# First layer of the first unit: sums two to a bank, weight tiles copied to PSUM for VectorE's subtraction

### What is the reference?

```python
linear_out = relu(x @ w_wide + b_wide)
h = x
for w, b in ((w0, b0), (w1, b1), (w2, b2), (w3, b3)):   # outputs 1024, 1024, 512, 256
    h = relu(h @ w + b)
return sigmoid(h @ w4 + b4 + linear_out)
```

### What was edited?

In unit 0 the first layer's eight sums lie two to a bank in banks 0 to 3. For each of its 13 weight tiles ScalarE, after the cast, copies `w_in` in two halves into two of banks 4 to 7, and VectorE subtracts from there, in two instructions of 512 columns where there were four of 256 from SBUF. The other layers of unit 0 use banks shifted by four, and unit 1 begins with the banks that are free first. Unit 0's first layer takes its sums in the order of `SHARED_ORDER`, tile by tile, in place of the split order of the first two tiles; relu waits for both sums of a bank. The first four sums of the second layer wait for no relu.

```diff
...
 XS = 2
 HS = 4
 HELD = 11
+SHARED_ORDER = (0, 2, 1, 3, 4, 6, 5, 7)
 PIECES = 4
 PIECE = 256
 ST1, ST2 = KT0, KT0 + M0
...
         logit = sb("logit", [1, UNIT])
         prob = sb("prob", [1, UNIT])
         bank = [ctx.enter_context(nc.psum_tensor(f"bank{m}", [P, 512], F32)) for m in range(8)]
-        LINEAR, LOGIT, LAST_LOGIT = bank[6], bank[5], bank[7]
+        LAST_LOGIT = bank[7]
         banks = (range(8), range(8), range(4), (4, 5))
+        LINEAR, LOGIT = 6, 5
 
         params_here, cat_here, cat_rest = sem("params_here"), sem("cat_here"), sem("cat_rest")
         w3_here, wn_here = sem("w3_here"), sem("wn_here")
...
 
         block = ctx.enter_context(nc.Block())
 
+        def home(u, b):
+
+            return bank[(b + 4) % 8 if u == 0 else b]
+
+        def sums(u, n, layer, m):
+
+            if u == 0 and layer == 0:
+                return bank[m // 4 * 2 + m % 2][:, m // 2 % 2 * n:(m // 2 % 2 + 1) * n]
+            return (bank[m] if layer == 0 else home(u, banks[layer][m]))[:, 0:n]
+
+        def place(u, layer, m):
+
+            return SHARED_ORDER.index(m | 2) if u == 0 and layer == 0 else m
+
         def wait(eng, s, value):
 
             if value > 0:
...
                     wait(eng, terms_split, u)
             else:
                 eng.wait_ge(h_split, HALVED * u + t + 1 - HS)
+
+        def copied(kt, half):
+
+            return bank[4 + kt % 2 * 2 + half]
 
         def raw(ap):
 
...
                 if STREAM * u + kt >= WS:
                     wait_used(act, *earlier(u, kt))
                 nc.scalar.copy(w_h[:, s, :], w_in[:, s, :]).then_inc(w_hi, 1)
+                if u == 0 and kt < ST1:
+                    wait(act, w_split, kt - 1)
+                    for half in range(2):
+                        of = slice(half * D0 // 2, (half + 1) * D0 // 2)
+                        nc.scalar.copy(copied(kt, half)[:], w_in[:, s, of]).then_inc(w_copied, 1)
 
             def split_x(u, n, q):
 
...
                 count = len(banks[layer])
 
                 def relu(m):
-                    act.wait_ge(summed, TILES * u + t0 + m + 1)
+                    act.wait_ge(summed, TILES * u + t0 + place(u, layer, m) + 1)
                     wait_slot(act, u, t0 + m, m)
-                    nc.scalar.activation(h_f[:, m % HS, 0:n], bank[banks[layer][m]][:, 0:n], ACT.Relu,
+                    nc.scalar.activation(h_f[:, m % HS, 0:n], sums(u, n, layer, m), ACT.Relu,
                                          bias=par[:, t0 + m:t0 + m + 1]).then_inc(relu_done[0], 1)
 
                 def hi(m):
...
                 dve.wait_ge(w_hi, kt + 1)
                 if kt >= WS:
                     dve.wait_ge(lo_stored[s], 16 * loads(0, kt - WS))
-                for piece in range(PIECES):
-                    of = slice(piece * PIECE, (piece + 1) * PIECE)
-                    last = nc.vector.tensor_tensor(w_l[:, s, of], w_in[:, s, of], raw(w_h[:, s, of]), ALU.subtract)
+                if kt < ST1:
+                    for half in range(2):
+                        of = slice(half * D0 // 2, (half + 1) * D0 // 2)
+                        dve.wait_ge(w_copied, 2 * kt + half + 1)
+                        last = nc.vector.tensor_tensor(w_l[:, s, of], copied(kt, half)[:], raw(w_h[:, s, of]), ALU.subtract)
+                else:
+                    for piece in range(PIECES):
+                        of = slice(piece * PIECE, (piece + 1) * PIECE)
+                        last = nc.vector.tensor_tensor(w_l[:, s, of], w_in[:, s, of], raw(w_h[:, s, of]), ALU.subtract)
                 last.then_inc(w_split, 1)
 
             def halves(n):
...
                 t0 = FIRST[layer]
 
                 def relu(m):
-                    dve.wait_ge(summed, TILES * u + t0 + m + 1)
+                    dve.wait_ge(summed, TILES * u + t0 + place(u, layer, m) + 1)
                     wait_slot(dve, u, t0 + m, m)
-                    nc.vector.tensor_scalar(h_f[:, m % HS, 0:n], bank[banks[layer][m]][:, 0:n], par[:, t0 + m:t0 + m + 1], 0.0,
+                    nc.vector.tensor_scalar(h_f[:, m % HS, 0:n], sums(u, n, layer, m), par[:, t0 + m:t0 + m + 1], 0.0,
                                             ALU.add, ALU.max).then_inc(relu_done[1], 1)
 
                 def split(m):
...
                     pe.wait_ge(w_hi, STREAM * u + kt + 1)
                     pe.wait_ge(lo_here[s], 32 * lo_loads(u, kt))
 
-            def products(dst, wh, wl, m, xh, xl, stop):
+            def products(dst, wh, wl, m, xh, xl, stop, shared=False):
 
                 cols = m if isinstance(m, slice) else slice(m * P, (m + 1) * P)
-                nc.tensor.matmul(dst, wh[:, cols], xh, start=False, stop=False)
-                nc.tensor.matmul(dst, wh[:, cols], xl, start=False, stop=False)
-                return nc.tensor.matmul(dst, wl[:, cols], xh, start=False, stop=stop)
-
-            def first_tile(u, t, sums, freed, wh, wl, xh, xl):
+                nc.tensor.matmul(dst, wh[:, cols], xh, start=False, stop=False, skip_group_check=shared)
+                nc.tensor.matmul(dst, wh[:, cols], xl, start=False, stop=False, skip_group_check=shared)
+                return nc.tensor.matmul(dst, wl[:, cols], xh, start=False, stop=stop, skip_group_check=shared)
+
+            def first_tile(u, n, t, layer, freed, wh, wl, xh, xl):
 
                 pe.wait_ge(h_hi, HALVED * u + t + 1)
-                for m, dst in enumerate(sums):
-                    cols = slice(m * P, (m + 1) * P)
-                    wait_relu(pe, u, freed + m)
+                for m in range(len(banks[layer])):
+                    cols, dst = slice(m * P, (m + 1) * P), sums(u, n, layer, m)
+                    if u > 0 or layer != 1:
+                        wait_relu(pe, u, freed + m)
+                    elif m >= 4:
+                        wait_relu(pe, u, freed + (2, 3, 6, 7)[m - 4])
                     nc.tensor.matmul(dst, wh[:, cols], xh, start=True, stop=False)
                     nc.tensor.matmul(dst, wl[:, cols], xh, start=False, stop=False)
                     if m == 1:
                         pe.wait_ge(h_split, HALVED * u + t + 1)
-                        nc.tensor.matmul(sums[0], wh[:, 0:P], xl, start=False, stop=False)
+                        nc.tensor.matmul(sums(u, n, layer, 0), wh[:, 0:P], xl, start=False, stop=False)
                     if m >= 1:
                         last = nc.tensor.matmul(dst, wh[:, cols], xl, start=False, stop=False)
                 return last
...
 
                 s, xs, b, stop = slot(u, kt), kt // 2 % XS, kt % 2, kt == KT0 - 1
                 for m in tiles:
-                    last = products(bank[m][:, 0:n], w_h[:, s, :], w_l[:, s, :], m, x_h[:, xs, b, 0:n], x_l[:, xs, b, 0:n], stop)
+                    last = products(sums(u, n, 0, m), w_h[:, s, :], w_l[:, s, :], m, x_h[:, xs, b, 0:n], x_l[:, xs, b, 0:n], stop, u == 0)
                     if stop:
                         last.then_inc(summed, 1)
                 return last
 
             def numerical(u, n, m):
 
-                nc.tensor.matmul(bank[m][:, 0:n], num_w[:, m * P:(m + 1) * P], num_x[:, 0:n], start=True, stop=False)
-
-            early, fifth, late = (0, 1, 2, 3, 7), (4,), (5, 6)
+                nc.tensor.matmul(sums(u, n, 0, m), num_w[:, m * P:(m + 1) * P], num_x[:, 0:n], start=u > 0 or m // 2 % 2 == 0, stop=False,
+                                 skip_group_check=u == 0)
+
+            def early(u):
+
+                return (4, 5, 6, 7, 3) if u == 1 else (0, 1, 2, 3, 7)
+
+            def fifth(u):
+
+                return (0,) if u == 1 else (4,)
+
+            def late(u):
+
+                return (1, 2) if u == 1 else (5, 6)
 
             def begin(u, n):
 
                 pe.wait_ge(num_split, u + 1)
-                if u > 0:
-                    for t in (FIRST[3] - 2, FIRST[3] - 1):
-                        wait_relu(pe, u - 1, t)
-                for m in early:
+                for t in (FIRST[3] - 2, FIRST[3] - 1):
+                    wait_relu(pe, u - 1, t)
+                for m in early(u):
                     numerical(u, n, m)
                 pe.wait_ge(x_split, KT0 * u + 1)
                 wait_w(u, 0)
-                input_tile(u, n, 0, early)
+                input_tile(u, n, 0, early(u))
 
             def last_logits(u, n):
 
...
 
             def unit(u, n, n_next):
 
-                for m in fifth:
-                    numerical(u, n, m)
-                input_tile(u, n, 0, fifth)
-                pe.wait_ge(x_split, KT0 * u + 2)
-                wait_w(u, 1)
-                input_tile(u, n, 1, early + fifth)
-                wait(pe, logits_read, u)
-                for m in late:
-                    numerical(u, n, m)
-                input_tile(u, n, 0, late).then_inc(w_used, 1)
-                input_tile(u, n, 1, late).then_inc(w_used, 1)
-                for kt in range(2, KT0):
+                if u == 0:
+                    pe.wait_ge(num_split, 1)
```

(46 more changed lines are left out.)

### Where does the old version spend its time?

How to read it: one execution, slowest core, us unless ns; L and a number is a source line. 1 busy time by engine, 2 the same in 40 slices (tenths; PEclk the granted TensorE clock), 3 DMA queues, 4 the chain that set the end, 5 groups by cost and what they waited for, 6 DMA issues and landing times.

```text
span 641.2 us, 8881 instructions
## 1 busy us (share of the span) xinstructions
PE 595.7 (93%) x3184; PEld 529.7 (83%) x3184; DVE 267.0 (42%) x626; ACT 259.5 (40%) x394; POOL 410.3 (64%) x423
## 2 busy tenths in 40 slices
PE   0195999999999999899999999999999999999998
PEld 0195999999999999799998888888887888888885
DVE  7455679633434542253163331362254334050223
ACT  4132456634736432164254230462434232261323
POOL 6777777777777777777777777777777774000000
PEclk9998899999999999999999999999999999999999
DMA  8749399989999677867775577777675576555500
GB/s 254 250 129 383 74 386 368 353 288 343 331 303 320 220 241 245 251 208 242 235 245 186 164 222 222 226 220 223 222 223 155 168 221 215 193 196 197 196 34 0
DMA packets 83113, 146.78 MB, mean 229 GB/s; under 512 B 14667, under 2 KB 15445, under 8 KB 83070
## 3 DMA queue, kind: packets, MB, share of 16 engines
q1 hardware_dynamic: 69604, 132.52, 60.4%
q0 software_dynamic: 13312, 13.66, 10.0%
q10 hardware_dynamic: 154, 0.04, 0.0%
HBM read 133.05 MB, written 13.12 MB: 228 GB/s over the span
## 4 chain that ended last, share of the span: by engine, by line
PE 58%; POOL 31%; issue 10%; DMA 1%; DVE 0%; ACT 0%; DVEq 0%
POOL rows L263 31%; PE bank L588 17%; PE bank L589 17%; PE bank L590 17%; PE bank L599 1%; PE bank L598 1%; PE bank L604 1%; DMA rows<-emb,idx 1%; PE bank L618 1%; DMA par<-params 0%; PE bank L602 0%; PE bank L643 0%; DVE x_l L455 0%; ACT prob L376 0%; PE bank L700 0%
## 5 line engine op out<-in xcount | busy, mean ns | idle before, releaser
L263 POOL DMA_INDIRECT rows<-emb,idx x416 | 408.7, 982 | 128.3 <-issue 126.5
L277 ACT CAST w_h<-w_in 128x1024 fp32r<-128x1024 f32 x125 | 128.9, 1048 | 185.8 <-DMA w_in<-w0e 67.0
L588 PE MATMUL bank<-x_h,w_h 128*128 128x512 f32 (+3 forms) x520 | 182.3, 351 | 11.1 <-DVE x_l L455 10.9
L589 PE MATMUL bank<-x_l,w_h 128*128 128x512 f32 (+3 forms) x520 | 181.7, 349 | 0.0
L590 PE MATMUL bank<-x_h,w_l 128*128 128x512 f32 (+3 forms) x520 | 181.6, 349 | 0.0
L588 PEld LDWEIGHTS bank<-x_h,w_h 128*128 128x128 f32 x520 | 99.4, 191 | 22.0 <-DVE x_l L455 11.9
L588 PE MATMUL bank<-even_h,w_h 128*128 128x512 f32 (+3 forms) x310 | 107.9, 348 | 0.4 <-DVE w_l L420 0.3
L590 PE MATMUL bank<-even_h,w_l 128*128 128x512 f32 (+3 forms) x310 | 107.6, 347 | 0.0
L589 PE MATMUL bank<-even_l,w_h 128*128 128x512 f32 (+3 forms) x310 | 107.6, 347 | 0.0
L590 PEld LDWEIGHTS bank<-x_h,w_l 128*128 128x128 f32 x520 | 99.3, 191 | 9.8
L589 PEld LDWEIGHTS bank<-x_l,w_h 128*128 128x128 f32 x520 | 99.3, 191 | 9.5
(11 more groups left out here) (78 smaller groups left out, 474.1 us busy)
## 6 DMA issues: line engine op xcount, KB each, us to landing
w_l<-lo_kept SPq DMA_DIRECT2D x200, 256.0 KB, 3.3
w_in<-w0e SPq DMA_DIRECT2D x130, 256.0 KB, 4.7
w_in<-w SPq DMA_DIRECT2D x120, 256.0 KB, 4.5
lo_kept<-w_l SPq DMA_DIRECT2D x25, 512.0 KB, 6.2
rows<-emb,idx POOLq DMA_INDIRECT x416, 4.0
h_f<-w SPq DMA_DIRECT2D x1, 512.0 KB, 4.7
h_f<-w0n SPq DMA_DIRECT2D x1, 308.0 KB
num_in<-num_t SPq DMA_DIRECT2D x2, 90.0 KB, 3.8
```

What stands on the lines that cost most here:

```text
L263: pool.indirect_dma_start(rows[q][:, c, :], None, emb, bass.IndirectOffsetOnAxis(ap=idx[:, at:at + 1], axis=0)).then_inc(rows_here[q], 16)
L277: nc.scalar.copy(w_h[:, s, :], w_in[:, s, :]).then_inc(w_hi, 1)
L588: nc.tensor.matmul(dst, wh[:, cols], xh, start=False, stop=False)
L589: nc.tensor.matmul(dst, wh[:, cols], xl, start=False, stop=False)
```

### How fast was the old version?

| | |
|---|---|
| time, median of 3 | 640.65 us (640.38 to 644.5) |
| profiled execution: its own time, span | 642.96 us, 641.2 us |
| granted TensorE clock, mean | 0.995 |
| PE (TensorE) busy | 595.7 us, 93% |
| DVE (VectorE) busy | 267.0 us, 42% |
| ACT (ScalarE) busy | 259.5 us, 40% |
| POOL (GpSimd) busy | 410.3 us, 64% |
| chain that ended last | PE 58%, POOL 31%, issue 10%, DMA 1% |

### What happened to the run time?

Change in run time: -0.37%.

The changed kernel took 639.79 us (median of 22 runs), the kernel before 641.71 us beside it (22 runs). The ratio of the runs is 0.9963, interval 0.9949 to 0.9977: 2.4 us less (0.0037 of 641.71), with 1.5 to 3.3 us inside the interval; the two medians lie 1.9 us apart. The forecast, 638.2 us from 640.65 us, was a ratio of 0.9962.

The account below looks back on a forecast made before the run. The end was taken to be set by GpSimd's gathers until 262.40 us, then TensorE; faster gathers give 640.65 - 2.5 = 638.2 us, copies covered by slack. Range 635.5 to 641.0 us, within 1% at 0.91.

Parts of the forecast that it names:

- The end moves with the gathers issued before 262 us: GpSimd's 416 gathers, one behind the other, set the end until 262.40 us; gathers issued before then move it.
- TensorE's own path has 2.3 us of slack: At TensorE's wait after the gathers' chain: its own path may come up to 2.3 us later without moving the end.
- The size of 2.5 us: Gathers over the first 135 us: 13/25 of 7.3 us excess is 3.8 us, about 2.5 us after other VectorE work.
- Removes waits of 0.3 us at most: The new order of sums was to remove TensorE waits of 0.3 us at most.
- ScalarE's copies lengthen the splits but are covered: 26 copies, about 14 us on ScalarE, delay finished low parts some 0.6 us; earlier rows and 2.3 us slack cover it.
- The way it might have gone slower: Gathers not helped; copies delay x's splits in five groups, 4 us in all, 2.3 us slack: 642.4 us.
- VectorE works about as long: VectorE's weight-tile subtractions: four times 418 ns against two longer instructions from PSUM, about the same time.

### Why was the prediction right?

**The main cause** is that VectorE's subtractions of the first layer's weight tiles no longer hold up GpSimd's gathers, because one operand lies in PSUM. With everything of the change kept and only that operand put back into SBUF, in the same two instructions of 512 columns, the kernel took 642.43 us, 1.0009 of the kernel before, where the changed kernel took 0.9963 and, measured again, 0.9957. The mean gather of the first 75 us was 1008 ns with the operand in SBUF and 973 and 967 ns with it in PSUM. Of the gathers that started while such a subtraction ran, 13 beside SBUF operands took 1123 ns in the mean, and 28 in the two traces of the changed kernel took 943 and 944 ns, none over 947 ns. So next to a subtraction from PSUM a gather is as fast as undisturbed (0.94 us).

The page "SBUF — State Buffer" of the Trainium skill, section "Who interferes with whom", says that a VectorE instruction with two SBUF inputs contends with a GpSimd instruction that reads SBUF, and one with at most one SBUF input outside the two-port modes does not contend. These runs agree: 1123 against 943 ns for the gathers that met a subtraction. No run here shows which port it is.

**"The end moves with the gathers issued before 262 us": held.** With the changed kernel's gathers put off by 2.8 us at the start of the second unit, and nothing else altered, the kernel took 643.29 us, 1.0013, against 0.9957 for the changed kernel beside it: 3.6 us of 642.68 us. That is somewhat more than the 2.8 us put in, but the intervals (0.9995 to 1.0031 and 0.994 to 0.9974) hold 2.8 us. Its profiled execution also lost some 1.5 us to a lower granted clock (0.86 and 0.80 between 265 and 275 us) behind its last long wait; whether the other executions did is not known.

**"TensorE's own path has 2.3 us of slack": used twice, and a step is missing.** The last long wait of TensorE is in the third unit, for rows gathered before 262 us; call it the last wait. In the kernel before, TensorE came to it at 267.2 us and waited until 269.5 us. Earlier gathers alone can therefore win 2.3 us at most; for the rest, and for any of the 2.3 us that the copies use up, TensorE has to come sooner too. The prediction took the slack as room for the copies and had no term for TensorE coming sooner. It did come sooner, and by much only with the operand in PSUM. These are the waits of TensorE in unit 0 for the rows of the fifth group of gathers, and the last wait (start of the matmul behind the wait, its length, and in brackets the wait), in the kernel before (L588, L455), in the kernel with only the operand back in SBUF in two instructions, and in the changed kernel's first trace:

```profile
63.65 0.58 PE L588 MATMUL bank<-x_h,w_h 128*128 128x256 f32 x1 [6.31 <-DVE x_l L455]
269.52 0.48 PE L588 MATMUL bank<-x_h,w_h 128*128 128x448 f32 x1 [2.34 <-DVE x_l L455]
```

```profile
62.06 0.58 PE L619 MATMUL bank<-x_h,w_h 128*128 128x256 f32 x1 [4.10 <-DVE x_l L486]
267.83 0.47 PE L619 MATMUL bank<-x_h,w_h 128*128 128x448 f32 x1 [0.38 <-DVE x_l L486]
```

```profile
61.37 0.39 PE L619 MATMUL bank<-x_h,w_h 128*128 128x256 f32 x1 [2.40 <-DVE x_l L486]
266.41 0.47 PE L619 MATMUL bank<-x_h,w_h 128*128 128x448 f32 x1 [3.15 <-DVE x_l L486]
```

TensorE came to the last wait at 267.2, 267.4 and 263.3 us. In the second trace of the changed kernel it came at 264.8 us, and with the operand back in SBUF and the subtractions in pieces of 256 columns (all else as changed) at 267.4 us; with the new order and banks alone it was 266.6 us. So in the traces with the operand put back into SBUF TensorE's own path was nearly the limit by itself (waits of 0.4 us and none), and the gain needed both: the rows sooner and TensorE sooner.

**Why TensorE came sooner is settled only in part.** In the traces of the kernel before and of the kernels with the operand put back, in two instructions and in pieces of 256, the wait for the fifth group was 6.3, 4.1 and 5.4 us, and the granted clock was 0.58 to 0.60 from 60 to 65 us and 0.72 to 0.73 from 65 to 70 us. In the changed kernel the wait was 2.4 and 1.5 us, and the clock stayed at 1.00 in one trace and was 0.67 for 5 us in the other. A value between 0.5 and 1 is a mixture of the two levels, 1.2 and 2.4 GHz, within the slice. The last gather of that group ended at 57.5, 56.1 and 55.9 us there and at 54.6 and 54.5 us in the changed kernel, which is the way the gathers reach this wait. But the time from that end to the start of VectorE's work on the rows varied too. With the new order and banks alone the gather ended at 56.0 us, VectorE began 3.9 us later and TensorE waited 2.4 us; with the operand put back in pieces of 256 it ended at 55.9 us, VectorE began 6.0 us later and TensorE waited 5.4 us. How much of the 2.4 us goes through each of the two paths, one trace of each kernel cannot tell.

**The size of 2.5 us: right in sum, in part by luck.** It was worked out as a share, 13 of 25 tiles, of 7 us of excess over the undisturbed gather of 0.94 us up to 135 us: 3.8 us, cut to 2.5 us for VectorE's other work. That excess contained one gather of 2.64 us, 1.7 us of it beyond the rest, beside eight subtractions without a pause in the kernel before:

```profile
44.76 2.77 DVE L420 TENSOR_TENSOR w_l<-w_in,w_h 128x256 fp32r<-128x256 f32 x8
```

No kernel with its operand in SBUF showed such a gather again: with the operand put back the longest of the first 275 us was 1.33 us in pieces of 256 and 1.32 us in halves. Without it, the mean over 0 to 135 us was 994 to 1000 ns in three other kernels that subtract from SBUF (the operand put back in pieces of 256, in halves of 512, and the new order alone), and 975 and 979 ns in the two traces of the changed one: 15 to 25 ns for each of 100 gathers, 1.5 to 2.5 us. So the gathers' steady part is about 2 us, a little under the forecast, and the same rule without the one long gather would have given less (13/25 of 5.6 us is 2.9 us, before the cut for other work). Some 3.4 to 3.9 us of excess stay in the changed kernel's first 100 gathers, much of it where VectorE works on other operands from SBUF. The time itself, 639.79 us, was 1.6 us over the forecast: the kernel before took 641.71 us beside it, 1.1 us more than in its first three runs, and the medians lie 1.9 us apart and not 2.5 us.

**"Removes waits of 0.3 us at most", of the new order and banks: held for the time.** With the order and the banks alone the kernel took 641.73 us, 1.0004 (0.9978 to 1.003). A wait it might have removed, at TensorE's start of unit 0's second layer, grew from 0.3 to 0.5 us.

**"ScalarE's copies lengthen the splits but are covered": held as far as the intervals reach.** The copies took 580 ns each, 14.3 us of busy time in all for an estimate of 14. From the start of a cast to the end of the low part a tile behind the fourth group took 2.96 us for 2.51 us, 0.45 us more where 0.6 us were expected. With copies made and their waits kept, but subtraction from SBUF in pieces of 256, the time was 0.9999 of the kernel before (0.9974 to 1.0025), and without copies 1.0004 (0.9978 to 1.003). Each is known to some 1.6 us, so a cost of the copies of up to about 2 us would not be seen. The way it might have gone slower, gathers not helped and the copies in the way, came to 642.4 us from 640.65 us, a ratio of 1.0027. The interval of the kernel with copies and pieces of 256 ends just below that, and the one with two subtractions of 512 columns (1.0009, to 1.003) doesn't rule it out.

**"VectorE works about as long": held,** 2 x 685 ns against 4 x 418 ns a tile, and back to back 1.29 against 1.43 us.

### What carries over to other kernels?

When a chain runs through GpSimd's gathers, look at the spread of their durations beside VectorE's instructions: the excess over the shortest, beside one kind of instruction, is what a second SBUF operand there may cost, and moving that operand to free PSUM banks can win it back if another engine has idle time for the copy. Price it by the mean of several executions or leave single outliers out: one gather of 2.64 us made up a quarter of the excess here. And ask when the engine that waits would come by itself: a wait of 2.3 us is all that an earlier arrival of what it waits for can give, and it can't be spent a second time on what the change adds. Here the rest came because earlier gathers go with shorter waits in the first unit too.

### What did the runs show of the hardware?

- A subtraction of 128x512 in fp32 took 685 ns with its first operand in PSUM and 687 ns with both in SBUF. VectorE lost nothing beside the gathers; GpSimd did.
- A gather is 0.94 us when undisturbed. Of 13 that started while a subtraction of 512 columns from SBUF ran, 11 took 1.0 to 1.32 us; in pieces of 256 columns it was 8 of 13, to 1.17 us. Of 28 that started while a subtraction with one operand in PSUM ran (two traces of the changed kernel) none took over 0.947 us. The one of 2.64 us was seen in a single trace.
- The rows of one and the same group (the fifth of unit 0) came in after different times: VectorE began on them 3.9 us after the end of its last gather in one trace and 6.0 us in another.
- The granted clock also fell without a long wait ahead. In the changed kernel's second trace TensorE's three waits between 40 and 75 us were 1.5, 1.5 and 1.9 us, and the clock was 0.67 from 70 to 75 us, with TensorE busy for all of these 5 us:

```profile
65.00:70.00 5.00, 3.14 (x26) 2.94 (x25) 4.08 (x13) 2.58 (x5) 3.78 (x5) 0.99 0.14 30
70.00:75.00 5.00, 5.00 (x32) 5.00 (x31) 3.18 (x11) 2.55 (x6) 4.04 (x4) 0.67 0.52 152
```

The kernel's other trace had waits of 1.5, 2.4 and 1.5 us there and a clock of 1.00 throughout. The columns are the stretch in us, its length, then busy us and instructions of TensorE's matmuls and weight loads, VectorE, ScalarE and GpSimd, the granted clock, the DMA share and GB/s.
